# Layer 1 of a factorization tower: one full fp32 matmul per tile in place of three rounded ones

**Profile.** The page is one execution under the profiler, slowest core; times in us unless marked ns, Lnnn a source line. Parts: engine busy times, 40 slices in busy tenths (PEclk is TensorE's granted clock), DMA queues, the critical chain, the costliest instruction groups (busy, mean ns, idle before and its releaser), DMA issues.

```text
span 786.7 us, 13057 instructions
## 1 busy us (share of the span) xinstructions
PE 680.7 (87%) x3061; PEld 535.0 (68%) x3061; DVE 555.9 (71%) x1549; ACT 488.6 (62%) x1531; POOL 537.9 (68%) x527
## 2 busy tenths in 40 slices
PE   1053699999999999997999999996999999999957
PEld 1051178777777777885877777885877778887736
DVE  1055279999999768784879677894889677886700
ACT  0016068787877886765567886664677876675540
POOL 6205749999767999996566979997666556666700
PEclk9995589999999999998999999998999999999969
DMA  3501227315322131224213131223203020331010
GB/s 97 146 21 34 64 83 210 107 41 91 76 44 83 31 85 35 61 52 66 73 21 87 17 85 34 77 44 65 71 26 85 20 93 2 89 48 24 14 20 1
DMA packets 46463, 47.65 MB, mean 61 GB/s; under 512 B 16941, under 2 KB 28062, under 8 KB 46305
## 3 DMA queue, kind: packets, MB, share of 16 engines
q1 hardware_dynamic: 42064, 45.66, 22.8%
q0 software_dynamic: 4320, 1.11, 2.0%
HBM read 16.67 MB, written 5.63 MB: 28 GB/s over the span
## 4 chain that ended last, share of the span: by engine, by line
PE 57%; DMA 14%; DVE 8%; POOL 8%; issue 7%; ACT 5%; SPq 2%; DVEq 0%; POOLq 0%; ACTq 0%
PE l_ps L829 13%; PE l_ps L830 12%; PE l_ps L831 12%; DMA shifted<-in_small 5%; PE l_ps L840 4%; DVE xd L673 4%; PE l_ps L846 3%; POOL e_next L361 3%; POOL scaled L387 3%; ACT scaled L484 2%; DMA x2q<-x_dram 2%; PE l_ps L810 2%; PE l_ps L811 2%; PE l_ps L812 2%; DMA shifted<-turned_dram 2%
## 5 line engine op out<-in xcount | busy, mean ns | idle before, releaser
L484 ACT ACTIVATE scaled<-l_ps,ep 128x128 f32<-128x128 f32 x1280 | 348.9, 384 | 137.8 <-PE l_ps L831 131.0
L673 DVE SCALAR_TENSOR_TENSOR xd<-l_ps,e_cur,xd 128x128 f32<-128x128 f32 x1152 | 331.1, 343 | 92.5 <-PE l_ps L831 85.9
L387 POOL TENSOR_TENSOR scaled<-scaled 128x512 f32<-128x512 f32 x192 | 246.9, 1309 | 113.4 <-ACT scaled L484 112.3
L829 PE MATMUL l_ps<-w1h,x1h 128*128 128x512 f32 (+1 forms) x640 | 279.7, 437 | 9.5 <-DVE xd L673 6.9
L830 PE MATMUL l_ps<-w1l,x1h 128*128 128x512 f32 (+1 forms) x640 | 252.4, 394 | 0.0
L831 PE MATMUL l_ps<-w1h,x1l 128*128 128x512 f32 (+1 forms) x640 | 252.0, 394 | 0.0
L361 POOL DMA_INDIRECT e_next<-in_tbl,idx_cur x135 | 131.6, 975 | 36.8 <-issue 25.4
L829 PEld LDWEIGHTS l_ps<-w1h,x1h 128*128 128x128 f32 x640 | 122.9, 192 | 46.4 <-DVE xd L673 18.6
L831 PEld LDWEIGHTS l_ps<-w1h,x1l 128*128 128x128 f32 x640 | 122.4, 191 | 26.4
L830 PEld LDWEIGHTS l_ps<-w1l,x1h 128*128 128x128 f32 x640 | 123.0, 192 | 20.3
L389 POOL TENSOR_TENSOR scaled<-scaled 128x512 f32<-128x512 f32 x63 | 80.6, 1303 | 20.9 <-ACT scaled L484 20.5
(11 more groups left out here) (80 smaller groups left out, 446.8 us busy)
## 6 DMA issues: line engine op xcount, KB each, us to landing
shifted<-turned SPq DMA_DIRECT2D x306, 78.0 KB
x2q<-x_dram SPq DMA_DIRECT2D x64, 64.0 KB
x_dram<-xd SPq DMA_DIRECT2D x15, 256.0 KB, 2.4
e_next<-in_tbl,idx_cur POOLq DMA_INDIRECT x135
e_dram<-ep SPq DMA_DIRECT2D x4, 320.0 KB
eblk<-e_dram SPq DMA_DIRECT2D x32, 40.0 KB
shifted<-turned_dram SPq DMA_DIRECT2D x4, 234.0 KB
shifted<-in_small SPq DMA_DIRECT2D x1, 790.0 KB
```

Of the source, the lines that this page charges most:

```text
L387: nc.gpsimd.tensor_tensor(s[step + 1], s[step], s[step + 1], ALU.add).then_inc(pool_added, 1)
L484: last = nc.scalar.activation(scaled[:, 2 * ja + tt, i * M:(i + 1) * M], l2_ps[:, 2 + tt, i * M:(i + 1) * M], ACT.Copy, scale=ep[:, TPG * ...
L673: nc.vector.scalar_tensor_tensor(out=acc, in0=y, scalar=e_col, in1=acc, op0=ALU.mult, op1=ALU.add).then_inc(fma_done, 1)
L829: nc.tensor.matmul(y, xh, w1h[:, rows], start=True, stop=False)
```

**Starting point.**

| | value |
|---|---|
| median of three runs | 785.91 us |
| span of the profiled execution | 786.7 us |
| TensorE matmul busy | 680.7 us (87%), 3061 instructions |
| VectorE busy | 555.9 us (71%) |
| ScalarE busy | 488.6 us (62%) |
| GpSimd busy | 537.9 us (68%) |
| chain that ended last | PE 57%, DMA 14%, DVE 8%, POOL 8%, issue 7%, ACT 5% |

**Computes.**

```python
x0 = xk = e                                   # (512, 39, 16), gathered from 39 tables
for W in [f0, f1, f2]:                        # (39*39, 128), (128*39, 128), (128*39, 128)
    z = einsum('bfd,bgd->bfgd', x0, xk).reshape(b, f * g, d)
    xk = einsum('bpd,pm->bmd', z, W)
    outs.append(xk)
z = concatenate(outs, axis=1).sum(-1)         # (512, 384)
h = concatenate([z, dense_ctx], axis=1)
h = maximum(h @ W_top1 + b_top1, 0)
h = maximum(h @ W_top2 + b_top2, 0)
y = h @ W_top3
```

**Modification.** The three matmuls of a tile become one matmul of unrounded fp32 operands. The filter is kept once (`w0`), not as two halves, and the steps that make halves of the filter and of the products are left out on ScalarE and VectorE. VectorE writes the products to one of four slots in SBUF, and waits before a slot is used again until TensorE is through with the tile four earlier. The PSUM bank of the products is given up.

```diff
+PAIR_SLOTS = 4
...
-        w0h = sb("w0h", [P, KT * M], F32R)
-        w0l = sb("w0l", [P, KT * M], F32R)
+        w0 = sb("w0", [P, KT * M])
...
-        ph = sb("ph", [P, 2, COLS], F32R)
-        pl = sb("pl", [P, 2, COLS], F32R)
+        pairs = sb("pairs", [P, PAIR_SLOTS, COLS])
...
-            def keep_pair_hi(n, t, slot, bank):
-
-                act.wait_ge(pairs_ok, n + 1)
-                act.wait_ge(l1_done, n - 1)
-                r = ROWS[t]
-                nc.scalar.copy(ph[0:r, slot, :], bank[0:r, :]).then_inc(pair_hi, 1)
...
-            def keep_pair_lo(n, t, slot, bank):
-                dve.wait_ge(pair_hi, n + 1 - KT)
-                r = ROWS[t]
-                nc.vector.tensor_tensor(pl[0:r, slot, :], bank[0:r, :], ph[0:r, slot, :].bitcast(F32),
-                                        ALU.subtract).then_inc(pair_lo, 1)
...
-                        if ahead and 1 <= s <= KT:
-                            keep_pair_lo(KT * (G + 1) + s - 1, s - 1, (KT * (gi + 1) + s - 1) % 2, pair_ps)
                         if ahead and s < KT:
-                            if not (first and gi == 0 and s == 0):
-                                dve.wait_ge(pair_lo, KT * G + s)
-                            form_pairs(KT * (G + 1) + s, s, G + 1, pair_ps)
+                            n = KT * (G + 1) + s
+                            if not (first and gi == 0 and s < PAIR_SLOTS):
+                                dve.wait_ge(l1_done, n + 1 - PAIR_SLOTS)
+                            form_pairs(n, s, G + 1, pairs[:, (KT * (gi + 1) + s) % PAIR_SLOTS, :])
...
             def contract_pairs(n, t, slot):
 
-                pe.wait_ge(pair_lo, n + 1 - KT)
+                pe.wait_ge(pairs_ok, n + 1)
                 r = ROWS[t]
-                w = slice(t * M, (t + 1) * M)
-                nc.tensor.matmul(l1_ps[:], w0h[0:r, w], ph[0:r, slot, :], start=(t == 0), stop=False)
-                nc.tensor.matmul(l1_ps[:], w0h[0:r, w], pl[0:r, slot, :], start=False, stop=False)
-                nc.tensor.matmul(l1_ps[:], w0l[0:r, w], ph[0:r, slot, :], start=False,
+                nc.tensor.matmul(l1_ps[:], w0[0:r, t * M:(t + 1) * M], pairs[0:r, slot, :], start=(t == 0),
                                  stop=(t == KT - 1)).then_inc(l1_done, 1)
```

More of the change, by code:

```diff
@@ L173, in build @@
         raw = scaled[:].rearrange("p s n -> p (s n)")
-        w0_a, w0_b, w0_s = (raw[0:ROWS[0], n * KT * M:(n + 1) * KT * M] for n in range(3))
+        w0_a, w0_b = (raw[0:ROWS[0], n * KT * M:(n + 1) * KT * M] for n in range(2))
         spare = {8: x2q[:].rearrange("p q m -> p (q m)"), 16: shifted[:].rearrange("p t n -> p (t n)")}
@@ L193, in build @@
         turn_ps = ctx.enter_context(nc.psum_tensor("turn_ps", [P, 512], F32))
-        pair_ps = ctx.enter_context(nc.psum_tensor("pair_ps", [P, 512], F32))
         l1_ps = ctx.enter_context(nc.psum_tensor("l1_ps", [P, 512], F32))
@@ L212, in build @@
         ids_in, w0_in, w1_in, w2_in, top_in = (sem(n) for n in ("ids_in", "w0_in", "w1_in", "w2_in", "top_in"))
-        w0_sum, w0h_ok, w0l_ok, w1h_ok, w1l_ok = (sem(n) for n in ("w0_sum", "w0h_ok", "w0l_ok", "w1h_ok", "w1l_ok"))
+        w0_sum, w1h_ok, w1l_ok = (sem(n) for n in ("w0_sum", "w1h_ok", "w1l_ok"))
         ident_zero, ident_ok, filled = sem("ident_zero"), sem("ident_ok"), sem("filled")
@@ L222, in build @@
         pairs_ok = sem("pairs_ok")
-        pair_hi = sem("pair_hi")
-        pair_lo = sem("pair_lo")
         l1_done = sem("l1_done")
@@ L440, in _ @@
             nc.scalar.copy(w1h[:, 0:W1_CUT], w1_raw[:, 0:W1_CUT]).then_inc(w1h_ok, 1)
-            act.wait_ge(w0_sum, 1)
-            nc.scalar.copy(w0h[0:ROWS[0], :], w0_s).then_inc(w0h_ok, 1)
             nc.scalar.copy(w1h[:, W1_CUT:], w1_raw[:, W1_CUT:]).then_inc(w1h_ok, 1)
@@ L538, in chunk @@
                             keep_turned(G + 2)
-                        if ahead and 1 <= s <= KT:
-                            keep_pair_hi(KT * (G + 1) + s - 1, s - 1, (KT * (gi + 1) + s - 1) % 2, pair_ps)
                         if ahead and s == KT + 1:
@@ L629, in _ @@
                     dve.wait_ge(w0_in, 32)
-                    nc.vector.tensor_tensor(w0_s, w0_a, w0_b, ALU.add).then_inc(w0_sum, 1)
+                    nc.vector.tensor_tensor(w0[0:ROWS[0], :], w0_a, w0_b, ALU.add).then_inc(w0_sum, 1)
             def form_pairs(n, t, G, to):
@@ L723, in _ @@
             keep_e(0)
-            dve.wait_ge(w0h_ok, 1)
-            nc.vector.tensor_tensor(w0l[0:ROWS[0], :], w0_s, w0h[0:ROWS[0], :].bitcast(F32),
-                                    ALU.subtract).then_inc(w0l_ok, 1)
             dve.wait_ge(w1h_ok, 1)
@@ L922, in _ @@
                 pe.wait_ge(pairs_ok, t + 1)
-                nc.tensor.matmul(l1_ps[:], w0_s[0:ROWS[t], t * M:(t + 1) * M], shifted[0:ROWS[t], t, :],
+                nc.tensor.matmul(l1_ps[:], w0[0:ROWS[t], t * M:(t + 1) * M], shifted[0:ROWS[t], t, :],
                                  start=(t == 0), stop=(t == KT - 1)).then_inc(l1_done, 1)
@@ L926, in _ @@
             pe.wait_ge(w1l_ok, 2)
-            pe.wait_ge(w0l_ok, 1)
             def layer3_and_mlp(c, gi, s, v):
@@ L956, in chunk @@
                                     pe.wait_ge(z1_added, G + 1)
-                                contract_pairs(KT * (G + 1) + t, t, (KT * (gi + 1) + t) % 2)
+                                contract_pairs(KT * (G + 1) + t, t, (KT * (gi + 1) + t) % PAIR_SLOTS)
                             if not first:
```

**Outcome.** Slower: a run takes 0.67% more time than it did.

The change made the kernel slower: 791.47 us (median of nine runs, 789.31 to 792.92) against 786.48 us (nine runs, 781.75 to 789.09). The ratio is 1.0067, with a 95% interval from 1.0050 to 1.0084, or +5.3 us. The span of the profiled execution is 790.9 us. Lines 784, 812 and 801 to 803 after are lines 810 to 812, 840 and 829 to 831 before.

What follows compares the result with a forecast made beforehand. The prediction took TensorE to set the pace of the group loop, with VectorE close behind. It added 15 us for the fp32 matmul and took off 7 us for relief, net +8 us: 794 us, range 785 to 801 us.

Steps and rivals of the forecast that it cites:

- The size on TensorE (17 us): Group loop: one fp32 matmul takes TensorE 0.16 us longer per tile than three rounded, about +17 us over 105 tiles.
- About nine tenths of it on the path, +15 us: Group loop: TensorE seldom waits, so about nine tenths of its added 17 us counts on the path, +15 us.
- I take off 7 us for the relief: TensorE's waits: less VectorE work saves 6 us at chunk starts, plus a little from the accumulation wait; 7 us off.
- the forecast's own order, price first: Whole kernel: first +15 us for the fp32 matmul on TensorE, then 7 us off for rounding work left out.
- Where the relief acts: Start of a chunk, before the x2-block wait: three VectorE subtractions of 0.69 us in each of three chunks, 6 us.
- ScalarE's relief brings nothing: Group loop: ScalarE loses 66.2 us of rounding copies; most rounding work lies beside a busy TensorE and brings nothing.
- The other side, 779 us: TensorE's waits close and loop hand-offs shorten, about 24 us against 17 us added; chance of faster by over 0.2%: 0.10.

**Why the prediction was right, and where it was off.**

The forecast was slower by 8 us, 794 us, and the kernel came out 5.3 us slower, at 791.5 us, inside the range of 785 to 801 us. The main cause is the one that was named: the full fp32 contraction of a tile holds TensorE for 0.86 us where three rounded ones hold it for 0.70 us, and TensorE is the engine that sets the pace. It is shown by a kernel that has all of the change but the form of the matmul. With three rounded matmuls on the same slots, and no rounding work on VectorE and ScalarE, it took 781.5 us, 0.9961 of the kernel before. The step from there to the changed kernel is 8.3 us by the ratios, and it turns a gain of 3.1 us into a loss of 5.3 us. A fourth rounded matmul, 0.93 us per tile, brought that kernel to 791.7 us in much the same way, so the cost is mainly time on TensorE; a cost of fp32 beside it is not shown.

Point by point:

- **The size on TensorE (17 us) was right.** The step was scaled from an fp32 product of 320 columns, recorded as two instructions, 0.54 us. The trace after has 0.86 us, and TensorE's busy time is 17.7 us above that of the kernel with three rounded matmuls on the slots.
- **"About nine tenths of it on the path, +15 us" was too much once the rounding work is gone.** Then 8.3 of 16.5 us reached the end. The profile's idle shares made TensorE look fully bound, but a part of its waits was slack that fills up: between the kernel with three rounded matmuls and the changed one TensorE's busy time rose from 675.7 to 693.4 us, and its idle time fell from 103.7 to 97.5. The wait for the turned embeddings, which hangs on gathered rows, was 14.2 us with three rounded matmuls, 12.2 with the fp32 one and 8.4 with four rounded ones. The difference lies in the one such wait of chunk 1, 5.9 and 2.8 us and then none; the others did not shrink in step. The stretch between two groups' first transfers of shifted rows in which it falls got shorter as its tiles got dearer: 44.9, 43.0 and 41.8 us. The clock has a part in that: between 360 and 380 us, behind this wait, the granted clock was 0.83, 0.91 and 1.00.
- **"I take off 7 us for the relief" was too much beside rounded matmuls.** Taking the rounding work away and keeping rounded matmuls gave 3.1 us (interval 0.8 to 5.3 us). Counted in this order, the two errors, 6.7 us too much loss and 3.9 us too much gain, partly cancelled, which is luck.
- **In the forecast's own order, price first, both terms come out nearer, for another reason.** With the fp32 matmul and the rounding work of both engines put back the kernel took 798.9 us, 12.6 us over the kernel before (8.6 to 16.4); taking that work away then gave 7.3 us. With VectorE's part alone, in its old order, it was 15.6 us over it (13.5 to 17.7). But the price there is not only time on TensorE: where VectorE's old load stood beside the fp32 matmul, TensorE waited 14.5 to 16.0 us for the accumulation on VectorE, against 6.9 us before and 6.2 us after the change. The forecast had no such term.
- **Where the relief acts was wrong for the dearer matmul.** About 6 us of it were put at the start of the later chunks, at TensorE's wait for the blocks of layer 2 that are read back from memory. But 8.3 of that wait's 11.2 us came at the end of the kernel before, 48 us after the last rounding step had begun, so 2.9 us at most could be had where the forecast looked. The wait did fall by 3.3 us, but it is as short, 7.9 us, with four rounded matmuls, so more work on TensorE shortens it too. Putting VectorE's old load back beside the fp32 matmul (799.5 us) made chunk 0 longer by 9.1 us and the ten groups after it no longer at all.
- **That ScalarE's relief brings nothing held.** With one ScalarE copy per tile put back the kernel took 791.3 us.
- **The other side, 779 us, did not come.** It needed the wait for the accumulation on VectorE and that for the blocks from memory to close; they went from 6.9 to 6.2 us and from 11.2 to 7.9 us only.

How much VectorE's relief is worth is not one number. Beside rounded matmuls it is 3.1 us, with ScalarE's. Beside the fp32 one it is 7.2 us (each product formed twice, 798.1 us) to 10.4 us (the product formed in PSUM and taken to SBUF by a second operation, as in the kernel before, 799.5 us). But in those two kernels the joins, the 15 additions of GpSimd's half of layer 2 to VectorE's, also stretched to 22.0 and 25.5 us in sum, against 16.8 us before and 12.1 us after the change. How much of the 7 to 10 us is the work and how much the stretched joins was not separated; no kernel was run with the joins kept off GpSimd's additions.

**What to carry to other kernels.**

Before swapping several rounded matmuls for one fp32 matmul, read the step between matmuls of both forms from the trace, and count the passes: here three rounded matmuls (0.70 us) were cheaper than one fp32 product in two instructions (0.86 us). When an engine is 90% busy, don't carry its added time over to the end at nine tenths: a part of it can go into waits that are there anyway. Here 8.3 of 16.5 us came through with the second engine relieved, and 12.6 to 15.6 us with it loaded as before. So price and relief can't be measured apart and added up: each depends on whether the other is in, and both are read stage by stage, not from busy time over the span.

**What was not expected of the hardware.**

The join of two SBUF tiles on VectorE (128x512) took 0.68 us alone and up to 3.60 us when additions of GpSimd ran beside it, and ended only behind them: the one above began at 150.47 us and ended at 154.03, after a pair of additions that ended at 153.47. The products, which read one operand from PSUM, took 0.68 to 0.70 us in the mean in every kernel. Over the 15 joins the sum moved between 12.1 and 25.5 us from kernel to kernel, though none of them changed the join. The Trainium skill's page "SBUF — State Buffer", under "SBUF: two separate sides", says that a VectorE instruction with two SBUF inputs and a GpSimd one that reads SBUF lock each other out, and that whichever starts first goes through. The traces agree with the first. On the second they are mixed: after the change a join that began at 219.02 us, 0.36 us ahead of an addition, took its 0.69 us, but the record of the join shown above begins 0.48 us ahead of the additions that it then outlasted.
